# Down projection of a gated FFN: high and low part of w_down in one 512-column product, halves added by VectorE

**Trace summary.** The page is one execution under the profiler, slowest core; times in us unless marked ns, Lnnn a source line. Parts: engine busy times, 40 slices in busy tenths (PEclk is TensorE's granted clock), DMA queues, the critical chain, the costliest instruction groups (busy, mean ns, idle before and its releaser), DMA issues.

```text
span 130.6 us, 2612 instructions
## 1 busy us (share of the span) xinstructions
PE 123.9 (95%) x974; PEld 116.0 (89%) x974; DVE 79.7 (61%) x202; ACT 75.4 (58%) x162; POOL 68.8 (53%) x89
## 2 busy tenths in 40 slices
PE   6899999996999999999999999999999999999991
PEld 2249799986999999699999999999999999999990
DVE  1279969677997794999786486662535512232211
ACT  1497639984576589668553883556496630345500
POOL 2200999889999998746270344452326350055500
PEclk9999999999999999999999999999999999999999
DMA  4999985000000000000000200000200000200011
GB/s 113 304 346 381 397 241 201 0 0 3 3 5 0 0 0 8 0 0 0 5 0 0 80 0 5 3 0 0 85 0 0 3 0 5 80 0 0 0 39 47
DMA packets 4353, 7.68 MB, mean 59 GB/s; under 512 B 560, under 2 KB 2096, under 8 KB 4212
## 3 DMA queue, kind: packets, MB, share of 16 engines
q1 hardware_dynamic: 4334, 7.50, 17.0%
q10 hardware_dynamic: 6, 0.01, 0.0%
HBM read 6.46 MB, written 1.05 MB: 57 GB/s over the span
## 4 chain that ended last, share of the span: by engine, by line
PE 60%; POOL 13%; DVE 11%; ACT 7%; issue 4%; DMA 3%; POOLq 0%; ACTq 0%
PE bank L1123 31%; PE bank L1136 18%; POOL wd_a L303 4%; POOL wug L309 4%; DMA x_res<-in_x 3%; PE bank L1003 3%; POOL rstd L263 2%; DVE st L644 2%; PE bank L1087 2%; PE bank L1109 2%; PE bank L1025 2%; POOL wd_b L303 2%; PE bank L1069 1%; ACT L518 1%; DVE xT L802 1%
## 5 line engine op out<-in xcount | busy, mean ns | idle before, releaser
L1123 PE MATMUL bank<-xh_home,wug 128*128 128x256 f32 x384 | 49.5, 285 | 0.3 <-DVE at L737 0.3
L1123 PEld LDWEIGHTS bank<-xh_home,wug 128*128 128x128 f32 x384 | 47.1, 191 | 0.9 <-issue 0.7
L314 POOL TENSOR_TENSOR hs<-front,hs 128x256 fp32r<-128x256 f32 x32 | 24.0, 758 | 33.1 <-ACT hs L527 33.1
L518 ACT ACTIVATE front<-bank,vecs 128x256 f32<-128x256 f32 x32 | 15.0, 472 | 20.3 <-PE bank L1123 20.1
L825 DVE SCALAR_TENSOR_TENSOR front<-bank,sc_up,front 128x256 f32<-128x256 f32 x32 | 15.2, 480 | 18.2 <-ACT front L518 18.2
L1136 PE MATMUL bank<-wdh,hs 128*128 128x256 f32 x192 | 23.7, 283 | 0.0
L1136 PEld LDWEIGHTS bank<-wdh,hs 128*128 128x128 f32 x192 | 23.3, 191 | 0.0
L527 ACT CAST hs<-front 128x256 fp32r<-128x256 f32 x32 | 12.8, 400 | 4.0 <-DVE front L825 4.0
L1025 PE MATMUL bank<-wqkv,xT 128*128 128x256 f32 x96 | 14.1, 288 | 0.1
L1025 PEld LDWEIGHTS bank<-wqkv,xT 128*128 128x128 f32 x96 | 12.2, 189 | 1.2 <-ACT xT L436 0.7
L261 POOL TENSOR_SCALAR veps<-mv 128x2 f32<-128x2 f32 x12 | 2.3, 192 | 19.8 <-DVE mv L647 19.1
(11 more groups left out here) (105 smaller groups left out, 194.1 us busy)
## 6 DMA issues: line engine op xcount, KB each, us to landing
wd_a<-in_w_d SPq DMA_DIRECT2D x1, 1024.0 KB, 8.6
front<-in_w_ug SPq DMA_DIRECT2D x2, 512.0 KB, 9.7
back<-in_w_ug SPq DMA_DIRECT2D x2, 512.0 KB, 5.0
out<-x_res SPq DMA_DIRECT2D x8, 128.0 KB, 1.9
wd_b<-in_w_qkv SPq DMA_DIRECT2D x3, 256.0 KB, 4.9
x_res<-in_x SPq DMA_DIRECT2D x1, 512.0 KB, 6.6
x_res<-in_x SPq DMA_DIRECT2D x1, 385.0 KB, 3.8
back<-in_ctx_t SPq DMA_DIRECT2D x1, 260.0 KB
```

The lines of the kernel that those rows point to most:

```text
L314: g.tensor_tensor(hs[:, 1, n % JB, :], sg[:, n % RING, :], hs[:, 0, n % JB, :].bitcast(F32), ALU.subtract)\
L518: a.activation(sg[:, n % RING, :], B("GU", n)[:, 0:SEQ], ACT.Silu, scale=vecs[:, V_WSUG + JB + j:V_WSUG + JB + j + 1]).then_inc(s["sg"], 1)
L1123: ins = mm(dst[:, n * SEQ:(n + 1) * SEQ], wug[:, wa, k, at_col + j * P:at_col + (j + 1) * P], xh[b][:, xb, k, :], start=(i == 0), stop=(i ...
```

**Starting point.**

| | before |
|---|---|
| median of 3 runs | 132.26 us |
| lowest and highest run | 132.08 us, 132.5 us |
| span of the profiled execution | 130.6 us |
| TensorE (PE) busy | 123.9 us, 95% of the span |
| VectorE (DVE) busy | 79.7 us, 61% |
| ScalarE (ACT) busy | 75.4 us, 58% |
| GpSimd (POOL) busy | 68.8 us, 53% |
| share of TensorE on the chain that ended last | 60% |
| TensorE clock granted (mean) | 1.000 |

**Computes.**

```python
x = x + _L0_attn_ref(_layernorm(x), ...)
x = x + _L0_xattn_ref(ctx_512, ctx_512, mask_SxS2_bk1, mask_BxS2_bf0, _layernorm(x), ...)
x = x + _L0_ffn_ref(_layernorm(x), ...)

# _L0_ffn_ref, INTER = 1024, HIDDEN = 256, SCALE = 64
x = fwht(x * SU_ug) / SCALE
x_up = x @ W_up.T * (Wscale_ug[:INTER] * SCALE)
x_gate = x @ W_gate.T * (Wscale_ug[INTER:] * SCALE)
x = jax.nn.silu(x_gate) * x_up
x = fwht(x * SU_dp) / SCALE
x = x @ W_down.T * (Wscale_dp * SCALE)
```

**Modification.** The down projection of every token tile now takes both parts of w_down in one product: the stationary block of h high meets 512 columns, w high and w low side by side, and the bank's two halves hold two partial sums. The products of h low with w high are added to the first half after them. For batches 0 to 2 both token tiles are done so; in the last batch tile 0 only, and tile 1 keeps the three products of 256 columns. VectorE adds the second half of the bank to x_res before it adds the first, for seven of the eight tiles, and waits for its own first add in between. TensorE now waits for h high ahead of the wide products and for h low only ahead of the narrow ones. VectorE does the statistics of batch 3 ahead of the add of batch 1 (it was the other way round). The new function `down_last` holds the last batch.

```diff
--- before.py
+++ after.py
@@ -214,7 +214,7 @@
                  "ug_hi ug_lo fly pre_hi pre_lo wd wd_hi "
                  "xT_hi ek eq z_eps z_inv at_hi "
                  "sx logit prob rsum x2 "
-                 "x3_hi xh_hi sg h_hi h_lo").split()
+                 "x3_hi xh_hi sg h_hi h_lo y_low").split()
         s = {n: sem("s_" + n) for n in names}
 
         block = stack.enter_context(nc.Block())
@@ -829,6 +829,9 @@
                 for i in range(ST):
                     t = ST * b + i
                     wait_full(dve, "Y", b, i)
+                    if t < TILES - 1:
+                        v.tensor_tensor(xs[:, t, :], B("Y", b, i)[:, HID:2 * HID], xs[:, t, :], ALU.add).then_inc(s["y_low"], 1)
+                        dve.wait_ge(s["y_low"], t + 1)
                     v.tensor_tensor(xs[:, t, :], B("Y", b, i)[:, 0:HID], xs[:, t, :], ALU.add).then_inc(read_of("Y", b, i), 1)
 
             v.memset(bias_raw, 0.0).then_inc(s["bias_zero"], 1)
@@ -931,8 +934,8 @@
                 if n == JB + 6:
                     xh_lo(2)
             softmax(3)
+            ln_stats(3, 3)
             add_y(1)
-            ln_stats(3, 3)
             for n in range(2 * JB, 3 * JB):
                 hidden(n)
                 if n == 2 * JB + 3:
@@ -1124,42 +1127,65 @@
                                  xh[b][:, xb, k, :], start=(i == 0), stop=(i == len(PASSES) - 1))
                 done(ins, "GU", JB * b + j)
 
+            def high_products(dst, b, i, j):
+                mm(dst[:, :].rearrange("p (l o) -> p l o", l=2), hs[:, 0, j, i * P:(i + 1) * P], wdh[:, :, j, :],
+                   start=(j == 0), stop=(j == JB - 1))
+
+            def low_product(dst, b, i, j):
+                return mm(dst[:, 0:HID], hs[:, 1, j, i * P:(i + 1) * P], wdh[:, 0, j, :], start=False, stop=(j == JB - 1),
+                          skip_group_check=True)
+
+            def block_products(dst, b, i, j):
+                for n, (wa, hb) in enumerate(((1, 0), (0, 0), (0, 1))):
+                    ins = mm(dst[:, 0:HID], hs[:, hb, j, i * P:(i + 1) * P], wdh[:, wa, j, :],
+                             start=(j == 0 and n == 0), stop=(j == JB - 1 and n == 2))
+                return ins
+
             def down(b):
 
                 dst = [take("Y", b, i) for i in range(ST)]
                 if b == 0:
                     for n in range(WDB):
                         wait_read(pe, "WD", n)
-
-                def block_products(i, j):
-                    for n, (wa, hb) in enumerate(((1, 0), (0, 0), (0, 1))):
-                        ins = mm(dst[i][:, 0:HID], hs[:, hb, j, i * P:(i + 1) * P], wdh[:, wa, j, :],
-                                 start=(j == 0 and n == 0), stop=(j == JB - 1 and n == 2))
-                    return ins
-
-                if b == BATCH - 1:
-
+                for i in range(ST):
                     for j in range(JB - 1):
-                        pe.wait_ge(s["h_lo"], JB * b + j + 1)
-                        block_products(0, j)
-                    block_products(1, 0)
-                    block_products(1, 1)
-                    pe.wait_ge(s["h_lo"], JB * b + JB)
-                    done(block_products(0, JB - 1), "Y", b, 0)
-                    for j in range(2, JB - 1):
-                        block_products(1, j)
-                    done(block_products(1, JB - 1), "Y", b, 1)
-                    return
+                        if i == 0:
+                            pe.wait_ge(s["h_hi"], JB * b + j + 1)
+                        high_products(dst[i], b, i, j)
+                    for name, n in SIDE.get((b, JB + i), ()):
+                        steps[name](n)
                 for i in range(ST):
                     for j in range(JB - 1):
                         if i == 0:
                             pe.wait_ge(s["h_lo"], JB * b + j + 1)
-                        block_products(i, j)
-                    for name, n in SIDE.get((b, JB + i), ()):
-                        steps[name](n)
+                        low_product(dst[i], b, i, j)
+                pe.wait_ge(s["h_hi"], JB * b + JB)
+                for i in range(ST):
+                    high_products(dst[i], b, i, JB - 1)
                 pe.wait_ge(s["h_lo"], JB * b + JB)
                 for i in range(ST):
-                    done(block_products(i, JB - 1), "Y", b, i)
+                    done(low_product(dst[i], b, i, JB - 1), "Y", b, i)
+                for name, n in SIDE.get((b, JB + ST), ()):
+                    steps[name](n)
+
+            def down_last():
+
+                b = BATCH - 1
+                dst = [take("Y", b, i) for i in range(ST)]
+                for j in range(JB - 1):
+                    pe.wait_ge(s["h_hi"], JB * b + j + 1)
+                    high_products(dst[0], b, 0, j)
+                for j in range(JB - 1):
+                    pe.wait_ge(s["h_lo"], JB * b + j + 1)
+                    low_product(dst[0], b, 0, j)
+                block_products(dst[1], b, 1, 0)
+                block_products(dst[1], b, 1, 1)
+                pe.wait_ge(s["h_lo"], JB * b + JB)
+                high_products(dst[0], b, 0, JB - 1)
+                done(low_product(dst[0], b, 0, JB - 1), "Y", b, 0)
+                for j in range(2, JB - 1):
+                    block_products(dst[1], b, 1, j)
+                done(block_products(dst[1], b, 1, JB - 1), "Y", b, 1)
 
             steps = {"mx": weights_product, "u": project, "T1": turn1, "SC": scores, "K": k_proj, "V": v_proj, "Q": q_proj,
                      "ST": state, "NUM": numerator, "AT": turn_at, "OUT": o_proj, "T3": turn3, "XH": hadamard_x, "WD": w_down}
@@ -1172,7 +1198,9 @@
                     gate_up(b, j)
                     for name, i in SIDE.get((b, j), ()):
                         steps[name](i)
-                down(b)
+                if b < BATCH - 1:
+                    down(b)
+            down_last()
 
 
 def kernel(**inputs):
```

**After the run.** New time over old: 0.9957, so close to no change.

| | before | after |
|---|---|---|
| median | 132.3 us | 131.84 us |
| ratio to before | | 0.9957, 95% interval 0.9942 to 0.9972 |
| span of the profiled execution | 130.6 us | 130.1 us |
| time of the profiled execution | | 131.88 us |
| TensorE busy | 123.9 us | 123.8 us |

What follows compares the result with a forecast made beforehand. TensorE bounds the kernel from 55 us on: 56 pairs save 0.56 to 0.8 us, less batch 0's lost 0.16 to 0.22, leaving 0.4 to 0.56 us; forecast 131.8 us, 0.35% less, range 131.2 to 132.35.

Steps and rivals of the forecast that it cites:

- The price of a wide product: Down projection: two products of 256 columns, 240 ns, become one of 512 at 230 ns, 10 to 14 ns saved a pair.
- What reaches the end: Of 56 pairs, 0.56 to 0.8 us of TensorE's work, the 40 of batches 1 to 3 count: 0.4 to 0.56 us.
- batch 0's share: Batch 0's 0.16 to 0.22 us, counted as lost in a longer TensorE wait; ScalarE and VectorE set the order behind it.
- VectorE's adds: Seven added adds of 0.36 to 0.42 us; two fit into VectorE's idle 1.42 us behind batch 0, the last tile gets none.
- the strongest way to a slower kernel: Adds delay up-half products behind each batch; TensorE waits some 0.4 us after each of three, about 133.0 us; slower had 0.12.
- the earlier start of the wide products: The first wide product starts sooner than h low would allow; this frees nothing, as nothing waited for it.
- the part of a product that doesn't grow with its columns: Down projection: all that merging two products into one can save, as the columns stay as many as before.

**Why the prediction was right.**

The kernel went from 132.3 to 131.84 us, ratio 0.9957 (0.9942 to 0.9972); forecast was 131.8 us. The main cause of the gain: TensorE sets the end behind 54 us, and in the down projection one product of 512 columns costs it 229 ns where two of 256 cost 240. With each of the 56 wide products split back into two of 256 columns, and all else of the change left in place, a batch's down projection took 5.76 us again (5.57 with wide products), and the stretch from the gate-and-up products at 54.7 us to the last add took 73.55 us, against 73.52 before the change and 73.04 after it.

**The price of a wide product.** The prediction took it from four products of 512 columns elsewhere in the kernel, 0.92 us for four, and so had 10 to 14 ns saved for a pair. Measured: 14 wide products in 3.20 us, 229 ns each, and 5.76 - 5.57 = 0.19 us for a batch's 16 pairs, 12 ns a pair. About 1 ns of the 12 comes from the narrow products (16 in 1.90 us, 119 ns each, in place of 120). Right in size.

**What reaches the end.** The prediction counted 40 of 56 pairs, 0.4 to 0.56 us, and batch 0's share as lost in a wait that VectorE and ScalarE set. Measured: 0.19 us in each of batches 1 and 2 and 5.77 - 5.69 = 0.08 us in the last, 0.46 of the stretch's 0.48 us. TensorE's wait behind batch 0 grew from 0.14 to 0.32 us, and the transposes of batch 3's attention behind it start 22.70 us into the stretch both before and after. With batch 0 alone split back the wait was 0.17 us and the transposes stood at 22.73 us. The reason given held too: ScalarE's table load of 1.28 us starts 17.63 us into the stretch in both kernels, VectorE's second product with the up half behind it at 20.78 us in both, and VectorE delivers the attention at the same place. Right.

**VectorE's adds.** The prediction put them into idle time. Its idle time behind batch 0 shrank from 1.42 to 0.50 us, and with the adds left out the stretch was 73.07 us against 73.04. Right, and the strongest way to a slower kernel, in which the adds delay the products with the up half behind three batches, didn't come about. That the last tile gets no second add matters: with that tile made wide too, the stretch took 73.46 us, as VectorE works 0.46 us longer behind TensorE's last product there.

**The order of the products.** The prediction gave it no share: it said that the earlier start of the wide products frees nothing, and priced a wide product whatever its neighbours. The first half held, the second was incomplete. With each narrow product right behind its wide one, each of batches 0 to 2 took 5.65 us, and the stretch 73.24 us. So by the traces, of the stretch's 0.48 us the wide products in alternation with narrow ones bring 0.28, and 0.20 come only when wide products follow wide ones and narrow ones narrow ones. The run times don't separate the two orders (ratio 0.9961 in alternation, 0.9957 grouped). The order without wide products brings nothing (73.55 us with every wide product split and the order kept). The price in the prediction came from four wide products in succession, and the changed kernel happens to make them in succession as well. The prediction didn't argue this, so that its sum met this case is in part luck. Why alternation costs 5 ns a pair was not isolated.

**What a product costs beside its columns.** The prediction called the saving "the part of a product that doesn't grow with its columns". I then took it for a fixed part of about 12 ns in every product. That fell for short products: with each wide product of two batches made as four of 128 columns, a product cost 111 ns, not 66, and the kernel took 138.84 us. It doesn't hold for every product of 256 columns either: those of the Hadamard transform of x in the same kernel cost 114 to 117 ns each, so that two cost 228 to 234 ns, about as much as one wide product, and widening them would have gained little or nothing by this reckoning. Why those of the down projection cost 120 ns was not isolated, and so the saving of 11 ns is a measured price of this place and not an explained one.

In the down projection 128, 256 and 512 columns cost 111, 120 and 229 ns, as if a floor of about 111 ns lay under each product with a stationary block of its own. That the load of the block is this floor is one reading, and it is not shown: weight loads were listed as busy without a gap at 111 ns a product, but also in the kernel before at 120 ns, and no smaller block was tried.

The Trainium skill, "TensorE: Matmul & The Clock Gate", section "LDWEIGHTS (loading the stationary operand)", gives the load's time in ns as its columns divided by 1.2, an estimate of 107 ns for 128 columns. The measured distance of 111 ns lies near it, while the trace lists one load with 192 ns from its start to its end, so the measurements neither confirm nor exclude it. The Trainium skill, "TensorE: Matmul & The Clock Gate", section "Back-to-back issue gap", has 262 cycles for 256 columns and 518 for 512 as the gap of matmuls taken alone, without the loads beside them. By these an estimate is 109 and 216 ns at 2.4 GHz, and 2.5 ns saved for a pair; here, with a load for each product and a granted clock of 1.00, it was 120 and 229 ns and 11 ns, and the measurement decides.

**What to carry to other kernels.**

Where TensorE sets the end, price a wider product by products of that width which the kernel already has, in the chain of waits and not by the mean of one. In the down projection there was 5% of the pair to gain from 256 to 512 columns, and nearly half from 128 to 256. Price the narrow products at their own place too: other products of 256 columns in this kernel cost 114 to 117 ns in place of 120, and leave little or nothing to gain. Keep the last tile on the path to the store free of the extra add. Look at the next wait behind each place that gets faster: of three batches that got 0.19 us faster here, one gave it all back. When two kinds of product are to be made, try all of one kind and then all of the other: by the traces that was 0.20 of 0.48 us here.

**What the runs showed of the hardware.**

- In the down projection a product with fp32r operands and its own load of a 128x128 stationary block cost 111 ns for 128 columns, 120 ns for 256 and 229 ns for 512, at a granted clock of 1.00.
- In the Hadamard transform of x such a product of 256 columns cost 114 to 117 ns (eight in 0.91 to 0.94 us).
- Grouped by width, a product of 512 and one of 256 columns, each with its own 128x128 block, cost 348 ns together, in alternation 353 ns (the mean of 16 pairs in each of three batches of one execution).
- ScalarE's load of its activation table took 1.28 us in the kernel before and in the kernel after.
